# A third PSUM bank in turn for the row maxima's scores, and projections in other tiles of a head

### What is the reference?

```python
cols = unfold(t)
cols_n = layernorm_cols(cols, ln_g, ln_b)
xr = einsum('bdn,ed->ben', cols_n, wr) + br
q, k, v = split(xr.T @ wqkv.T)              # 8 heads of 18, 4 spans of 1024 tokens
attn = softmax(einsum('bhsnd,bhsmd->bhsnm', q, k) * SCALE)
o = einsum('bhsnm,bhsmd->bhsnd', attn, v)
t = fold(einsum('ben,fe->bfn', o, we) + be + cols)
```

### Which lines change?

The bank of `misc` becomes a third bank of `two`. The scores for the maxima go through the three banks in turn, numbered by half tiles and the parity of the head, and run one half tile further ahead: in half tile k TensorE issues `p1` of k+1, which waits for the maximum of three halves before it. Ahead of the heads (`alone=True`) two banks stay in use. The transposed maxima go into a corner of `aux[1]`, with waits that order this against the projections in that bank; the first `turn_c` of a head is one tile later, and `stats` come ahead of it. The projection steps sit in tiles 9-11, 13-15, 17-19, 21-23 in place of 9-11, 14-16, 17, 18, 20, 21, 22, 24.

```diff
-        two = ctx.enter_context(nc.psum_tensor("two", [P, 2, BANK], F32))
+        two = ctx.enter_context(nc.psum_tensor("two", [P, 3, BANK], F32))
-        misc = bank("misc")
+        misc = two[:, 2, :]
+        turned, turned_alone = (t[:, BANK - P // 2:BANK].bitcast(BF16) for t in (aux[1], wsum))
...
+        def p1_bank(k, par, alone):
+            return two[:, k % 2 if alone else (k + par) % 3, :]
...
-            def p1(n, par, s, q, i):
+            def p1(n, par, s, q, i, alone=False, second=False):
                 tile = slice(s * SPAN + q * P, s * SPAN + (q + 1) * P)
-                pe.wait_ge(max_done, FAR + 64 * n + 2 * (8 * s + q) + i - 1)
-                mm(two[:, i, :], Q6[0:PROD, par, tile],
+                k = 2 * (8 * s + q) + i
+                if alone or (par == 0 and k < 2):
+                    pe.wait_ge(max_done, FAR + 64 * n + k - 1)
+                elif second and k < 3:
+                    pe.wait_ge(max_done, FAR + 64 * n)
+                else:
+                    pe.wait_ge(max_done, FAR + 64 * n + k - 2)
+                mm(p1_bank(k, par, alone), Q6[0:PROD, par, tile],
...
-                qkv_slots = (9, 10, 11, 14, 15, 16, 17, 18, 20, 21, 22, 24)
+                qkv_slots = (9, 10, 11, 13, 14, 15, 17, 18, 19, 21, 22, 23)
                 for s in range(SPLIT):
...
-                    if nxt:
-                        pe.wait_ge(qk_in[1 - par][s], START + 96 * (r + 1 + par))
                     for i in range(KT):
                         q = KT * s + i
                         for half in range(2):
-                            if nxt:
-                                p1(n + 1, 1 - par, s, i, half)
+                            for k in range(0 if q + half == 0 else 2 * q + half + 1, min(2 * q + half + 2, 2 * Q)):
+                                if nxt:
+                                    if k % (2 * KT) == 0:
+                                        pe.wait_ge(qk_in[1 - par][k // (2 * KT)], START + 96 * (r + 1 + par))
+                                    p1(n + 1, 1 - par, k // (2 * KT), k // 2 % KT, k % 2, second=first)
                             p2(n, par, s, i, half)
...
-                        if i == 3 and s == 0:
+                        if pre and 1 <= q < 5:
+                            stats(g, aux[1], q - 1)
+                        if i == 4 and s == 0:
+                            if not pre:
+                                pe.wait_ge(vt_used, START + 2 * UN)
                             turn_c(n, 1)
                         if i == 3 and s == 2 and nxt:
+                            if pre:
+                                pe.wait_ge(qn_ready, START + 4 * g + 2)
                             turn_c(n + 1, 0)
                         if pre:
-                            if 1 <= q < 5:
-                                stats(g, aux[1], q - 1)
                             if q == 12:
+                                pe.wait_ge(ct_ready, START + 2 * n + 2)
                                 spread_rstd(g, aux[1][:, :])
                             if q in qkv_slots:
                                 k = qkv_slots.index(q)
+                                if k == 9:
+                                    pe.wait_ge(ct_ready, START + 2 * n + 3)
                                 qkv(g, par, k // 3, k % 3, folded, g - LEAD + 2)
...
-            def row_max(n, s, q, i):
+            def row_max(n, par, s, q, i, alone=False):
...
-                            if h == 7 and s == 0:
+                            if h == 9 and s == 0:
                                 take_c(n, 1)
```

More of the change, by code:

```diff
@@ L746, in pv, with turn_c @@
                 last.then_inc(pv_done, 1)
-            def turn_c(n, half):
+            def turn_c(n, half, alone=False):
                 pe.wait_ge(c_step, START + 5 * (2 * n + half + 1))
                 pe.wait_ge(ct_ready, START + 2 * n + half)
-                pe.transpose(misc[:, BANK - P // 2:BANK].bitcast(BF16),
+                pe.transpose(turned_alone if alone else turned,
                              cparts[:, half, :, :].rearrange("p a k -> p (a k)"), identb[:, :]).then_inc(tr_ready, 1)
@@ L765, in project_alone @@
                         if first == 1:
-                            turn_c(0, 0)
+                            pe.wait_ge(rstd_done, START + g + 1)
+                            turn_c(0, 0, alone=True)
                 if first != 1:
@@ L780, in first_scores @@
                 for half in range(2):
-                    p1(0, 0, k // KT, k % KT, half)
+                    p1(0, 0, k // KT, k % KT, half, alone=True)
             for j in range(4):
@@ L1129, in residue @@
                                          op1=ALU.subtract).then_inc(r_ready, 1)
-            def row_max(n, s, q, i):
+            def row_max(n, par, s, q, i, alone=False):
                 dve.wait_ge(p1_ready, FAR + 64 * n + 2 * (8 * s + q) + i + 1)
-                dve.tensor_reduce(mxs[:, s // 2, i, (s % 2) * 8 + q:(s % 2) * 8 + q + 1], two[:, i, :],
+                dve.tensor_reduce(mxs[:, s // 2, i, (s % 2) * 8 + q:(s % 2) * 8 + q + 1],
+                                  p1_bank(2 * (8 * s + q) + i, par, alone),
                                   AX_X, ALU.max).then_inc(max_done, 1)
@@ L1152, in split_c, with take_c @@
                 op.then_inc(c_step, 1)
-            def take_c(n, half):
+            def take_c(n, half, alone=False):
                 dve.wait_ge(tr_ready, START + 2 * n + half + 1)
                 dve.wait_ge(c_stored[half], START + 48 * n)
-                dve.tensor_copy(cT[:, half, :], misc[0:48, BANK - P // 2:BANK].bitcast(BF16)).then_inc(ct_ready, 1)
+                dve.tensor_copy(cT[:, half, :], (turned_alone if alone else turned)[0:48, :]).then_inc(ct_ready, 1)
             def invert_den(m):
@@ L1181, in project_alone @@
                         if first == 1:
-                            take_c(0, 0)
+                            take_c(0, 0, alone=True)
                     if t:
@@ L1195, in first_maxima @@
                     for half in range(2):
-                        row_max(0, tile // KT, tile % KT, half)
+                        row_max(0, 0, tile // KT, tile % KT, half, alone=True)
             for k in range(13):
@@ L1213, in step @@
                             if nxt:
-                                row_max(n + 1, s, i, half)
+                                row_max(n + 1, 1 - par, s, i, half)
                             if h < 5 and s == 0:
```

### What does the profiler show before the change?

One profiled execution on the slowest core, in us unless ns is written; L12 is line 12 of the kernel. 1 busy time (PEld: TensorE's weight loads), 2 busy tenths in 40 slices (PEclk: granted clock), 3 DMA queues, 4 the chain that ended last, 5 costly groups with the idle time before them and its releaser, 6 DMA issues.

```text
span 8054.3 us, 186127 instructions
## 1 busy us (share of the span) xinstructions
PE 7516.7 (93%) x52148; PEld 3131.6 (39%) x52148; DVE 4990.4 (62%) x9805; ACT 4027.7 (50%) x7374; POOL 1521.3 (19%) x1509
## 2 busy tenths in 40 slices
PE   3899989999999999999999999999999999589999
PEld 1334334444444444444444444444444333233333
DVE  3577766777677777767776767676777676022222
ACT  0156655656566666656565656565656666000000
POOL 0211212222222222222122222222222100100000
PEclk9799999999999999999999999999999999599999
DMA  3212222222222222222222222222222121211100
GB/s 72 61 53 59 62 69 68 75 69 73 73 67 77 62 77 67 77 68 78 65 77 68 77 68 78 65 78 68 76 68 73 54 60 47 51 31 30 31 18 4
DMA packets 493064, 502.51 MB, mean 62 GB/s; under 512 B 248064, under 2 KB 374640, under 8 KB 491972
## 3 DMA queue, kind: packets, MB, share of 16 engines
q1 hardware_dynamic: 492340, 492.67, 23.0%
HBM read 351.86 MB, written 138.27 MB: 61 GB/s over the span
## 4 chain that ended last, share of the span: by engine, by line
PE 83%; DVE 10%; issue 4%; DMA 1%; SPq 1%; DVEq 0%; POOL 0%; ACT 0%; ACTq 0%; POOLq 0%
PE wsum L744 19%; PE two L725 18%; PE aux L689 12%; PE score L733 11%; PE score L880 8%; DVE mxs L1133 8%; PE aux L716 5%; PE aux L664 2%; PE two L866 1%; PE misc L889 1%; PE aux L674 1%; PE aux L701 1%; PE aux L700 1%; DVE qn L1121 1%; PE wsum L873 1%
## 5 line engine op out<-in xcount | busy, mean ns | idle before, releaser
L1133 DVE TENSOR_REDUCE mxs<-two 128x1 f32<-128x512 f32 x6144 | 4060.0, 686 | 1875.2 <-PE two L725 1862.2
L942 ACT ACTIVATE Pt<-score 128x512 f32<-128x512 f32 x6144 | 3525.2, 598 | 2492.1 <-PE score L733 2388.1
L725 PE MATMUL two<-K,Q 108*128 108x512 bf16 x6144 | 2371.8, 387 | 198.6 <-DVE mxs L1133 69.4
L733 PE MATMUL score<-Q,K 111*128 111x512 bf16 x6144 | 2339.3, 381 | 9.8 <-ACT Pt L942 8.3
L744 PE MATMUL wsum<-Pt,Vh 128*32 128x256 f32 x24576 | 1649.2, 386 | 4.0 <-issue 3.9
L725 PEld LDWEIGHTS two<-K,Q 108*128 108x128 bf16 x6144 | 617.1, 100 | 2074.0 <-DVE mxs L1133 1643.2
L689 PE MATMUL aux<-T3c,wc 96*108 96x512 f32 x2304 | 1195.6, 606 | 20.9 <-DVE qn L1121 15.8
L744 PEld LDWEIGHTS wsum<-Pt,Vh 128*32 128x32 f32 x24576 | 641.9, 109 | 860.6 <-issue 485.3
L733 PEld LDWEIGHTS score<-Q,K 111*128 111x128 bf16 x6144 | 597.8, 97 | 486.3 <-ACT Pt L942 243.1
L1301 POOL COPY Vh<-Vall 128x144 f32 (+1 forms) x384 | 117.3, 306 | 3437.6 <-PE wsum L744 3437.3
L880 PE MATMUL score<-Vall,w2s 96*128 x1536 | 674.2, 595 | 0.0
(11 more groups left out here) (122 smaller groups left out, 3359.2 us busy)
## 6 DMA issues: line engine op xcount, KB each, us to landing
qkp<-parts SPq DMA_DIRECT2D x192, 324.0 KB
wc<-wc_all SPq DMA_DIRECT2D x87, 486.0 KB
Q<-qkp SPq DMA_DIRECT2D x384, 108.0 KB
K<-qkp SPq DMA_DIRECT2D x384, 108.0 KB
OPc<-o_pad SPq DMA_DIRECT2D x48, 742.5 KB
Rb<-rden_pad SPq DMA_DIRECT2D x192, 185.6 KB
o_pad<-On SPq DMA_DIRECT2D x1536, 20.6 KB
Q<-qkp SPq DMA_DIRECT2D x384, 72.0 KB
```

Source lines behind the costliest of these rows:

```text
L725: mm(two[:, i, :], Q6[0:PROD, par, tile], K6[0:PROD, par, s * SPAN + i * BANK:s * SPAN + (i + 1) * BANK], start=True, stop=True).then_inc( ...
L733: mm(score[i][:, :], K6[:, par, tile], Q6[:, par, s * SPAN + i * BANK:s * SPAN + (i + 1) * BANK], start=True, stop=True).then_inc(p2_ready, 1)
L942: act.activation(Pt[:, kt % 4, i * BANK:(i + 1) * BANK], score[i][:, :], ACT.Exp, scale=SCALE).then_inc(exp_done, 1)
L1133: dve.tensor_reduce(mxs[:, s // 2, i, (s % 2) * 8 + q:(s % 2) * 8 + q + 1], two[:, i, :], AX_X, ALU.max).then_inc(max_done, 1)
```

### How long did it take before?

| | |
|---|---|
| time, median of 3 runs | 8063.33 us (8055.35 to 8067.25) |
| profiled execution | 8056.11 us, span 8054.3 us |
| TensorE matmul busy | 7516.7 us, 93% |
| VectorE busy | 4990.4 us, 62% |
| ScalarE busy | 4027.7 us, 50% |
| GpSimd busy | 1521.3 us, 19% |
| granted TensorE clock, mean | 0.976 |
| chain that ended last, by engine | PE 83%, DVE 10%, issue 4%, DMA 1% |

### What was predicted before the run?

TensorE sets the pace, waiting for maxima; the exponentials cap a plain place's gain at 0.17 us. At 1.5 us a head, 96 heads give 144 us, less some 15: 8063 less about 130, so 7935 us, range 7855 to 8030.

### What happened to the run time?

| | before | after |
|---|---|---|
| time, median | 8061.99 us (8055.35 to 8067.25, 4 runs) | 7882.87 us (7876.90 to 7895.09, 4 runs) |
| profiled execution, span | 8054.3 us | 7874.0 us |
| TensorE matmul busy | 7516.7 us, 93% | 7451.7 us, 95% |
| span less TensorE busy | 537.6 us | 422.3 us |
| VectorE on the chain | 10% | 2% |

The account below looks back on a forecast made before the run.

Parts of the forecast that it names:

- The second ring takes over: In plain tiles the exponentials' scores keep two banks, so a third bank for the maxima gives 0.17 us at most.
- the price of a plain tile: Gain between two blocks of weighted sums in plain tiles: at most 0.17 us, taken as 0.1 us.
- The count of nine: Plain places in each head that gain from the third bank: nine, at 0.1 us each.
- The scaling between two maxima: Last scaling of a projection, 0.68 us on VectorE: extra bank and half-tile lead hide it, returning 0.6 us once a head.
- The last ten heads: Heads without projections: together with waits where one head's banks follow another's, some 15 us off the gain.
- 1.5 us a head: Sum of gains in each head: 0.6 us at the scaling and nine times 0.1 us; 144 us in 96 heads.
- The parts held to be neutral: New projection tiles keep the number of plain stretches about equal; new waits for the bank's corner are met several half tiles earlier.
- the case for a slower kernel: Exponentials already hold plain tiles; transposed maxima cost TensorE 0.34 us twice a head, 59 us in 86 heads: 8122 us; slower 0.06.

### Why was the prediction right, and where its sizes were off?

**The main cause.** The kernel became 179 us faster because the scores for the row maxima got a third bank, so that TensorE no longer waits for a maximum of two half tiles before. With the third bank and the projections left in their old tiles the kernel took 7873.27 us (ratio 0.9770); with the projections moved and two banks 8079.34 us (1.0017); with three banks and no half tile of lead 7870.80 us (0.9762). So neither the moved projections nor the lead is needed. All runs with a third bank also hold the transposes of the maxima in another place, which is what frees the bank; these were not taken out by themselves, but their own tiles show no gain to speak of: tiles 3 and 4, the places of the first transpose, took 3.68 us together before and 3.63 us after, 0.05 of the 1.95 us that a head without a fold gained, and tile 19, the place of the second, took 2.04 us before and 2.03 us with three banks and the projections in their old tiles. The maxima themselves still take 0.68 us each, but their share of the chain that ended last fell from 8% to less than the page lists. The Trainium skill, page "Perfetto Trace Analysis", section "Matmuls", says that independent groups of matmuls should rotate through different PSUM banks so that the evacuation of one overlaps the next group's matmuls; these runs agree: with a third bank in the rotation the time fell to 0.977 of that with two.

**Forecast: 7935 us, 7855 to 8030, faster. Measured: 7882.87 us.** The direction and the range held; the gain of 179 us was 1.4 times the 128 us forecast for it.

**The second ring takes over: right.** The forecast held that a third bank gives only part of the wait, since the other scores keep two banks (a second ring) that are freed by the exponentials. After the change TensorE's gap in a plain tile, one in which it makes only scores, stands ahead of those scores (0.41 us from the maxima's score at 6320.83 to the other at 6321.24 in place of 0.22). With the exponentials cut to half their width the changed kernel took 7725.24 us and its plain tile 0.87 us in place of 1.12; the same cut gave the kernel before only 9 us (ratio 0.9989).

**The step that failed: the price of a plain tile.** The forecast took 0.59 us for each exponential, let the fourth score of a burst start no sooner than 1.60 us after the first, got 0.17 us from this as the most that a plain place could give, and booked 0.1 us of it, without a reason for the rest, in nine places a head. A plain tile gained 0.22 us, and 0.29 us in tiles 6 and 8, where small operations of VectorE stand between the maxima: more than twice the 0.1 us. The bound itself was a little low. The 0.59 us is what four exponentials take that span 2.37 us, and that group had itself waited for its scores, which came late because of the maxima: the starts of its members are 0.53, 0.65 and 0.60 us apart in the trace, and the third began 0.42 us after its own score, as one does that waited for it. In the kernel after, where the score is there in time, the second exponential of a burst starts 0.49 us after the first, and the fourth score 1.56 us after the first. The Trainium skill, page "ScalarE: Activation LUTs", section "What ACT_TABLE_LOAD costs", states that activations back to back overlap by about 93 ns; the trace agrees to about 10 ns, with 0.597 us listed for each and 0.494 us between two starts. The count of nine did not hold either: in a middle head tiles 0, 6 and 8 gained 0.26, 0.29 and 0.29 us, while tiles 28 and 30 gained nothing. That fewer places gained, at a higher price, made the sum of a middle head come out closer than its terms: that part is luck.

**The scaling between two maxima: right.** Forecast 0.6 us once a head. The tile behind it took 1.93 us, 0.60 us more than tile 0 of the same head, a plain one (1.33 us), and takes 1.12 us with three banks in both placements of the projections, and without the half tile of lead too, which the forecast gave a part in it; with two banks it stays at 1.93 us. So 0.60 us of its 0.81 us are the scaling, and the other 0.21 us are again the gain of a plain tile. It is the largest single gain of a head: 0.81 of 1.95 us.

**The last ten heads: wrong sign.** The forecast took 15 us off for them and for the edges between heads. Without projections nearly every even tile of a head is plain, and these heads gained most: 28.1 us in nine heads, 3.1 us each, where a middle head gains 1.8 us (136.1 us in 76). At 1.5 us a head the 76 middle heads stood at 114 us in the sum, so that some 22 us of the shortfall of about 50 lie there; most of the rest lies in the last heads.

**The parts held to be neutral: nearly so.** The moved projections were expected to change nothing, and alone the kernel with them was slower by 0.07 to 0.27%. The cause stays open: a typical head took 64.14 us with them as without, and of the 23.0 us by which the trace of that run is longer only 4.3 us lie in the 76 middle heads, and 16.7 us from head 86 on, where there are no projections. The waits for the transposed maxima in the projections' bank, on which the case for a slower kernel rested, show no price: tile 19, which holds that transpose and a projection, takes 2.93 us in the changed kernel and 2.93 us with the projections moved and the old bank for the transposes.

### What carries over to other kernels?

When two engines drain two rings of buffers that one producer fills in turn, the slower ring hides the other: before pricing another buffer, work out the pace that the second ring allows, and expect that much and no more. A cut of the second consumer's work was worth 0.1% here before the first ring was widened, and 2% after. Take a consumer's own pace from a stretch in which its input lies ready, not from the span of a group that may have waited inside. Price the stretches by what fills them: those with the least other work for the producer, here the last heads, gain most.

### What did the runs show that was not expected?

A wait of TensorE can be listed as busy: the same 52148 matmuls were busy for 7516.7 us before and 7451.7 us after, and the waits of about 0.29 and 0.15 us in a plain tile before (0.51 and 0.37 us from a score to the next matmul in place of 0.22) were mostly covered by the listed 0.38 us of the matmul ahead. Of the 198.6 us of idle time listed ahead of the maxima's scores the trace put 69.4 us down to the maxima, far less than the 179 us that were to be had.

The half tile of lead changed next to nothing, 0.11 us at the start of a head: by the program's order, with it TensorE issues a score earlier by half a tile, but waits there for the maximum of a score that was issued in the same half tile as without it.
